# Four graph layers on one core: the additions and norms at the turn between batches in another order

## What was changed

At a turn GpSimd adds its columns of tile 0 after group 1 is normalised, ahead of the power of group 2, and those of tile 1 right behind that power. A semaphore, `first_added`, holds tile 1 back until VectorE has added its part of tile 0. VectorE forms the last layer's sums in PSUM (the scaling with ReLU in place, then the addition of `xb` on the way to `yv`) instead of in SBUF. It begins the first tile after the variance of group 2 instead of ahead of the sums of group 3, and normalises groups 2 and 3 behind the variance of group 3. Statistics of the groups get places of their own for this.

```diff
--- before.py
+++ after.py
@@ -233,6 +233,7 @@
         ys_ready = sem("ys_ready")
         var_ready = sem("var_ready")
         rstd_ready = sem("rstd_ready")
+        first_added = sem("first_added")
         x_ready = sem("x_ready")
         dve_step = sem("dve_step")
         stored = sem("stored")
@@ -1020,7 +1021,7 @@
                     dve.wait_ge(row_turned, b * len(TURNED))
                 dve.wait_ge(row_loaded[K_slot(T - 1)], K_loaded(b, T - 1))
                 dve.wait_ge(adjT_ready, b * N1 + 2 * (NT - SLOTS))
-                add_columns(0, POOL_COLS, (T - SLOTS) * P)
+                add_columns(0, POOL_COLS, (T - SLOTS) * P).then_inc(first_added, 1)
                 dve.wait_ge(pool_added, b * T + 1)
                 weigh(b, 0, 0)
 
@@ -1229,13 +1230,37 @@
                     for I in RELAID:
                         turn_row(b + 1, I)
                 for g in range(NG):
-                    if g == NG - 1 and not is_last:
-                        begin_first_tile(b + 1)
                     sum_L3(b, g, result, seen, grp)
-                    variance(yv[g % 2])
-                    if g < 2 and not is_last:
-                        turn_row(b + 1, (EXTRA, SPLIT)[g])
-                    normalise(b, X_L3, g, xb, yv)
+                    variance_L3(g)
+                    if not is_last:
+                        if g < 2:
+                            turn_row(b + 1, (EXTRA, SPLIT)[g])
+                        if g == 2:
+                            begin_first_tile(b + 1)
+                    if g < 2 or is_last:
+                        normalise_L3(b, g)
+                if not is_last:
+                    normalise_L3(b, 2)
+                    normalise_L3(b, 3)
+
+            def variance_L3(g):
+                lo, hi = g * G, (g + 1) * G
+                for t in range(lo, hi):
+                    last = dve.bn_stats(stats[:, t, :], yv[g % 2][:, t - lo, :])
+                link(last)
+                for t in range(lo, hi):
+                    last = dve.bn_aggr(moments[:, t, :], stats[:, t, :])
+                link(last)
+                dve.tensor_scalar(var[:, lo:hi], moments[:, lo:hi, 1], LN_EPS, None, ALU.add).then_inc(var_ready, 1)
+
+            def normalise_L3(b, g):
+                lo, hi = g * G, (g + 1) * G
+                dve.wait_ge(rstd_ready, b * X_ALL + (X_L3 + g + 1))
+                for t in range(lo, hi):
+                    last = dve.tensor_scalar(xb[:, t, :], yv[g % 2][:, t - lo, :], moments[:, t, 0:1], rstd[:, t:t + 1],
+                                             ALU.subtract, ALU.mult)
+                last.then_inc(x_ready, 1)
+                dve.wait_ge(x_ready, b * X_ALL + (X_L3 + g + 1))
 
             def sum_L1(b, g, result, seen):
                 r = result(X_L1, g, 4 + g % 2)
@@ -1250,9 +1275,9 @@
 
             def sum_L3(b, g, result, seen, grp):
                 r = result(X_L3, g, 3)
-                dve.tensor_mul(yv[g % 2], r, over(grp(dinv, g))).then_inc(post_read, 1)
+                link(dve.scalar_tensor_tensor(r, r, 0.0, over(grp(dinv, g)), ALU.max, ALU.mult))
+                dve.tensor_add(yv[g % 2], r, xb[:, g * G:(g + 1) * G, :]).then_inc(post_read, 1)
                 seen(X_L3, g)
-                link(dve.scalar_tensor_tensor(yv[g % 2], yv[g % 2], 0.0, xb[:, g * G:(g + 1) * G, :], ALU.max, ALU.add))
 
             dve.wait_ge(u_flipped, 2 * NG)
             begin_first_tile(0)
@@ -1295,15 +1320,18 @@
 
                 if b:
                     pool.wait_ge(row_turned, b * len(TURNED))
-                pool.wait_ge(adjT_ready, b * N1 + T)
+                    pool.wait_ge(x_ready, (b - 1) * X_ALL + (X_L3 + 2))
+                else:
+                    pool.wait_ge(adjT_ready, T)
                 add_row(b, 0)
 
+            def begin_second_tile(b):
+
+                pool.wait_ge(first_added, b + 1)
+                add_row(b, 1)
+
             def batch(b, is_last):
 
-                pool.wait_ge(adjT_ready, b * N1 + 2 * (NT - SLOTS + 1))
-                if b:
-                    pool.wait_ge(x_ready, b * X_ALL)
-                add_row(b, 1)
                 for i in range(T):
                     J = T - 1 - i
                     pool.wait_ge(deg_ready, b * T + (i + 1))
@@ -1360,12 +1388,16 @@
                 add_eye(2)
                 add_eye(3)
                 for g in range(NG):
-                    if g == NG - 1 and not is_last:
+                    if g == 2 and not is_last:
                         begin_first_tile(b + 1)
-                    norm(X_L3, g)
+                    pool.wait_ge(var_ready, b * X_ALL + (X_L3 + g + 1))
+                    power(rstd[:, g * G:(g + 1) * G], var[:, g * G:(g + 1) * G], G, rstd_ready)
+                    if g == 2 and not is_last:
+                        begin_second_tile(b + 1)
 
             pool.wait_ge(u_split, 1)
             begin_first_tile(0)
+            begin_second_tile(0)
             for b in range(B):
                 batch(b, b == B - 1)
 
```

## What the kernel has to compute

```python
def layer0(x, W, U, w_scale):                 # K and its degrees are made anew for each batch
    A = sigmoid(U @ U.T)
    K = 0.5 * (W + W.T) * A
    d = rsqrt(maximum(K.sum(-1), 1e-12))
    return w_scale * ((K * d[:, :, None] * d[:, None, :]) @ x)

def layer3(x, adj, kernel):                   # the last layer
    adj = adj + eye(n)
    d = adj.sum(-1) ** -0.5
    return relu((d[:, :, None] * adj * d[:, None, :]) @ (x @ kernel))

x = layernorm(x + layer0(x, adj, U, w_scale))
x = layernorm(x + layer1(x, adj, ...))        # three products with adj, in float32 accuracy
x = layernorm(x + layer2(x, adj, ...))        # mean over neighbours
x = layernorm(x + layer3(x, adj, kernel))
```

## The kernel as it stood

| | |
|---|---|
| time, median of 3 runs | 2333.86 us (2332.99 to 2335.46) |
| the profiled execution's own time | 2329.95 us |
| its span | 2328.2 us |
| TensorE busy | 2155.7 us, 93% |
| VectorE busy | 1885.6 us, 81% |
| ScalarE busy | 1300.1 us, 56% |
| GpSimd busy | 735.7 us, 32% |
| chain that ended last | TensorE 60%, VectorE 26%, issue 6%, GpSimd 3% |
| granted TensorE clock | 0.98 |

### One profiled run, no edit

How to read it: one execution, slowest core, us unless ns; L and a number is a source line. 1 busy time by engine, 2 the same in 40 slices (tenths; PEclk the granted TensorE clock), 3 DMA queues, 4 the chain that set the end, 5 groups by cost and what they waited for, 6 DMA issues and landing times.

```text
span 2328.2 us, 30232 instructions
## 1 busy us (share of the span) xinstructions
PE 2155.7 (93%) x10473; PEld 1214.9 (52%) x10520; DVE 1885.6 (81%) x3883; ACT 1300.1 (56%) x1642; POOL 735.7 (32%) x601
## 2 busy tenths in 40 slices
PE   6899988999889998899988999889998899988998
PEld 5258542584426844268442684427744277432863
DVE  2999689995899958999589895898858888699874
ACT  6677246771477715767057661667616675166750
POOL 1800338003370034700356003650036401373022
PEclk9999999999999999999999999999999999999999
DMA  7620565206652066420764207632176222661000
GB/s 272 229 37 1 91 211 178 37 1 100 219 161 37 1 107 232 141 37 1 131 229 121 37 5 145 236 95 37 16 159 235 70 37 33 167 231 32 1 1 10
DMA packets 567531, 239.88 MB, mean 103 GB/s; under 512 B 539990, under 2 KB 540884, under 8 KB 553428
## 3 DMA queue, kind: packets, MB, share of 16 engines
q1 hardware_dynamic: 567380, 237.95, 39.6%
HBM read 233.57 MB, written 18.87 MB: 108 GB/s over the span
## 4 chain that ended last, share of the span: by engine, by line
PE 60%; DVE 26%; issue 6%; POOL 3%; ACT 2%; DMA 2%; POOLq 0%; DVEq 0%
PE ps L539 20%; DVE work L1014 11%; PE ps L551 10%; PE ps L553 10%; PE ps L552 10%; DVE work L990 6%; DVE adjT L1005 3%; PE ps L655 3%; PE ps L565 2%; POOL rstd L1275 2%; DMA rows<-in_adj 2%; PE ps L643 1%; PE ps L575 1%; DVE xa L983 1%; PE ps L501 1%
## 5 line engine op out<-in xcount | busy, mean ns | idle before, releaser
L1146 DVE TENSOR_TENSOR adj_lo<-adjT,adj_hi 128x1024 fp32r<-128x1024 f32 x512 | 614.1, 1223 | 70.7 <-PE ps L553 35.9
L859 ACT ACTIVATE adj_hi<-adjT 128x1024 fp32r<-128x1024 f32 x512 | 541.0, 1060 | 171.4 <-PE ps L553 171.4
L1275 POOL TENSOR_TENSOR rstd<-var,neghalf 128x4 f32<-128x4 f32 (+1 forms) x136 | 139.6, 1027 | 1437.7 <-DVE var L977 1350.1
L551 PE MATMUL ps<-adj_hi,msg_hi 128*128 128x512 f32 x1024 | 408.8, 399 | 1.0
L553 PE MATMUL ps<-adj_hi,msg_lo 128*128 128x512 f32 x1024 | 399.1, 390 | 0.0
L552 PE MATMUL ps<-adj_lo,msg_hi 128*128 128x512 f32 x1024 | 398.9, 390 | 0.0
L788 ACT ACTIVATE ps<-ps 128x1024 f32<-128x1024 f32 x256 | 259.1, 1015 | 165.4 <-PE ps L515 165.3
L1014 DVE SCALAR_TENSOR_TENSOR work<-ps,work 128x1024 f32<-128x1024 f32 x256 | 305.8, 1222 | 25.4 <-ACT ps L788 18.1
L1291 POOL TENSOR_TENSOR work<-rows,adjT 128x1024 f32<-128x1024 f32 x128 | 305.6, 2387 | 51.4 <-DMA rows<-in_adj 43.3
L833 ACT ACTIVATE work<-ps 128x512 f32<-128x512 f32 x96 | 57.2, 596 | 472.2 <-PE ps L539 409.4
L575 PE MATMUL ps<-work,xs 128*64 128x512 f32 x1024 | 260.3, 610 | 8.9 <-ACT xs L808 8.9
(11 more groups left out here) (101 smaller groups left out, 2332.7 us busy)
## 6 DMA issues: line engine op xcount, KB each, us to landing
rows<-in_adj SPq DMA_DIRECT2D x108, 1024.0 KB, 4.9
rows<-in_adj SPq DMA_DIRECT2D x80, 512.0 KB, 5.7
rows<-in_adj SPq DMA_DIRECT2D x112, 256.0 KB, 4.6
relaid<-in_adj SPq DMA_DIRECT2D x56, 256.0 KB, 5.1
rows<-relaid SPq DMA_DIRECT2D x14, 768.0 KB, 4.3
work<-in_adj SPq DMA_DIRECT2D x28, 256.0 KB, 4.3
xa<-in_x SPq DMA_DIRECT2D x32, 128.0 KB, 2.5
half_sums<-work SPq DMA_DIRECT2D x256, 0.5 KB, 2.1
```

What stands on the lines that cost most here:

```text
L551: pe.matmul(ps[:, g, :], msg_hi[:, k, :], adj_hi[:, h, o, :], start=(k == 0), stop=False)
L859: act.activation(adj_hi[:, n % HI_SLOTS, :, :], piece(n), ACT.Copy).then_inc(hi_ready, 1)
L1146: dve.tensor_sub(adj_lo[:, n % LO_SLOTS, :, :], piece(n), adj_hi[:, n % HI_SLOTS, :, :].bitcast(fp32)).then_inc(lo_ready, 1)
L1275: pool.tensor_tensor(dst, base, neghalf[:, 0:cols], ALU.pow).then_inc(done, 1)
```

## Timing with the edit

Faster: a run takes 2.2% less time than it did.

The changed kernel takes 2282.74 us (median; 2278.64 to 2286.21) against 2334.66 us before (2332.99 to 2335.64) on the same chip: a ratio of 0.978, 95% interval 0.976 to 0.9795.

What follows compares the result with a forecast made beforehand. The prediction took VectorE's in-order work at seven batch turns as the limit: 6.4 us lost, a floor allowing 5.8, less 0.5, so 5.3 us times seven is 37 us; 2333.9 - 37 = 2297 us, between 2289 and 2309.

Steps and rivals of the forecast that it cites:

- VectorE's order at the turn: Seven turns between batches: VectorE's in-order work lets tile 0's second half be weighed only at 909.40 us; 6.4 us lost ahead.
- The parts of it: VectorE's losses at each turn: normalisation of group 2 2.03 us, tile 1 addition some 2.1, idle waits 1.12 and 1.13.
- two idle waits of 1.1 us: At each turn VectorE idles twice for a power of GpSimd, 1.12 and 1.13 us; the change finishes powers behind other work.
- The floor: Tile 0's last 512 columns need the transposed matrix's last copies, done at 901.65 us; weighing at best 903.6, 5.8 us earlier.
- The half microsecond taken off for new meetings of the two engines: At each turn, 0.5 us taken off the gain for GpSimd's power meeting VectorE's first addition, leaving 5.3 us.
- the stage behind the turn: Behind the turn VectorE stays the limit, its weighings waiting 2.7 us for ScalarE over 91 us; gains should stay gained.
- The way to the other side: GpSimd's in-order tile 1 addition waits for a load or blocks statistics, delaying powers and norms: 2341 us; chance slower 0.04.
- three holds of 2.4 us: At a turn, three blockings by GpSimd's tile 1 addition of about 2.4 us each would use up the 6.4 us gain.

## Afterwards

### Why the prediction was right about VectorE's order and too small without TensorE's clock

**VectorE's order at the turn set the pace: right.** The forecast took its gain from VectorE's in-order work between two batches. The stretch from the end of one batch's last product to the second weighing of the next (VectorE's multiplication of half a row tile by its sigmoid) fell from 14.05 us to 8.19 us (once 8.43) at the seven turns, 40.8 us of the 52 in all. That is the main cause. Nothing behind the turn gave it back: the stretch that follows became shorter too.

**The parts of it: right.** For each turn the forecast counted 2.03 us for a norm held behind GpSimd's addition, 2.1 us for VectorE's addition for tile 1, and two idle waits of 1.1 us. In the changed kernel these instructions take 0.98 and 1.22 us, and one wait of 0.31 us is left. Taken back one at a time from the changed kernel, each part lengthened the turn: GpSimd's addition for tile 1 behind the norms again by 2.14 us (2296.29 us for the kernel), the norms directly behind their variances by 1.70 us (2292.53 us), and the sums in SBUF again by 2.5 us (2307.11 us). The three make 6.3 us and the turn gained 5.8, so they overlap. The Trainium skill ("SBUF — State Buffer", section "Who interferes with whom") says that VectorE with two SBUF inputs contends with a GpSimd instruction that reads SBUF, and that with at most one SBUF input, outside the 2-port modes, it does not. The traces agree on both sides: the addition of `xb` with its other operand in PSUM takes 0.42 us beside GpSimd's addition, the form with both operands in SBUF 1.80 and 1.97 us. The norm, which takes one tensor and two columns of numbers from SBUF, was held as well: 3.01 us beside GpSimd's addition, 0.98 without it.

**The floor: right, and met.** ScalarE's last copy into the transposed matrix was named as what VectorE cannot get ahead of, 5.8 us a turn at best. The measured mean is 5.83 us (40.8 / 7). The half microsecond taken off for new meetings of the two engines was not needed: 5.3 x 7 = 37 us should have been 41. GpSimd's power did become longer by such a meeting (1.42 us instead of 1.01, beside VectorE's addition for tile 0), but that power was not what the turn waited for.

**TensorE's clock: left out, and this is the step that failed.** The forecast's sum held VectorE's time alone. It said that VectorE stays the limit in the stage behind the turn, where it waits only 2.7 us for ScalarE, and gave that stage no gain. Before the change TensorE stood idle for 7.06 us at each turn, waiting for that weighing, and its granted clock then fell to 0.50, 1.2 GHz, for 6.8 us (10.2 us at two turns), over its next transposes and products. ScalarE's sigmoids came late by that, and more than half of the 2.7 us were its mark: all three waits stand within 12 us behind the start of that weighing, and they are 1.2 us in all after the change. With the weighing earlier, TensorE's idle time is 1.20 us (once 1.44) and the clock stays at 2.4 GHz behind all seven turns. In the profiled executions this shows as 6.9 us between the second and the sixth weighing of the seven batches. Alone, with the turn at its old length of 14.05 us and TensorE filled with unused matmuls in its idle time, the old kernel took 2324.23 us instead of 2336.15: 12 us, between 7 and 15 by the interval. 41 + 12 is 53 us, against 52 measured; VectorE's 41 us alone would have given 2294 us, inside the forecast range of 2289 to 2309. The profile page of the kernel before hinted at it with a mean granted clock of 0.98: 2% short of full speed, at half clock, is 93 us of the span (2328 x 0.02 / 0.5); after, at 0.993, it is 32 us. The Trainium skill ("TensorE: Matmul & The Clock Gate", section "What's actually happening") says that "the default state is throttled, and activity releases the throttle"; by that rule filling idle time with any matmuls should help, and the run with the unused ones agrees.

**The way to the other side: did not happen.** GpSimd's in-order queue might have held the norms behind a late load. Its addition for tile 1 started at once, at 882.85 us behind its power, and took 2.36 us; the statistics beside it were not held. The 2341 us given for this way do not come out of its own figures: three holds of 2.4 us less the 6.4 us are 0.8 us a turn, 2339.5 us.

What stays open is the exact size of the clock's part. The traces show 6.9 us of it behind the turns, the run with the unused matmuls 12 us of median. Half clock also comes and goes elsewhere: over the first product of layer 1, behind 2.45 us of idle time of TensorE that both kernels have, the changed kernel still has it for 3.4 us in five of the eight batches, the kernel before in six. That was left as it was. The 3.0 us by which these products were shorter in the profiled execution are not shown to come from the change.

### What to carry to other kernels

When an instruction takes several times as long in one place as elsewhere, look at what the other engine of the pair VectorE and GpSimd does at that moment; the cure may be to lay the additions of one under instructions of the other that have an operand in PSUM. So moving an operand to PSUM can pay though it saves no instruction. Count a stage by the last release that cannot be moved (here ScalarE's copy), not by the sum of the waits alone. And when a wait that is taken away had TensorE idle for several microseconds, look at the granted clock behind it and add what the slow stretch costs; a cheap way to measure that is to fill the gap with matmuls that nobody reads.

### What the runs showed of the hardware that was not expected

The clock's fall depends on the length of the idle time ahead of it, but not on that alone. Turns whose following stretch (second to sixth weighing) was longer than 7.46 us, by TensorE's idle time at that place:

| kernel | idle time of TensorE | slow stretches behind 7 turns |
|---|---|---|
| changed kernel | 1.20 us, once 1.44 | 0 |
| the one before, gap filled | 1.9 us | 0 |
| norms directly behind their variances | 2.9 us | 0 |
| GpSimd's addition for tile 1 put back | 3.3 us, once 3.6 | 4 |
| sums back in SBUF | 3.7 us, once 4.0 | 6 |
| the one before | 7.1 us | 7 |

The same 3.33 us were followed by a slow stretch at some turns and not at others within one execution; that kernel's times spread over 6 us, 2293.4 us at a mean granted clock of 0.994 to 2299.82 us at 0.990. Nor does the table give a safe length. Ahead of the first product of layer 1, where TensorE also stood idle for 0.34 and 0.78 us shortly before, a gap of 2.45 us was followed by a product longer than 32.74 us in 26 of the 48 batches of the six kernels.

In the changed kernel the statistics (0.21 us each for 128 x 64) took the same beside GpSimd's addition and without it, as did VectorE's instructions with one operand in PSUM (0.42 to 0.43 us for 128 x 256).
